# Pairing two turned products, then two score products, in a two-layer attention kernel

## The diff under test

- The pair of products that share the row groups: before, one turned product and one score product; after, first two turned products (maps 0 and 2, then 1 and 3), then the two products of a score unit. In the first layer a score unit now has one map of either half; before, it had two of one half.
- The turned row maxima take a bank of the turned products (`ps_t`), and ScalarE copies them out; before, they took a score slot and VectorE copied them. The second turned output of each group goes into the bank of the sums (`ps_o`); the first sum of the next group waits until it is divided.
- In the second layer the diagonal's mask is no longer added by TensorE: VectorE adds it and takes the minimum in one `tensor_tensor_reduce` for each block of 128.
- Group 0's stacks get memory of their own, shared with buffers of the projection, and are loaded during the last projection chunk. The next loads and the first `set_rows` come in another order.
- In the projection's first chunk, the turning of the input stands before a small weight product, and that product's copy later.

```diff
+FIRST_LOAD = {(PLAIN, 1): 0, (PLAIN, 4): 1}
...
+            def first_load(h):
+
+                if h == 0:
+                    for n in range(PARTS):
+                        sp.wait_ge(q_stored[n], 16 * (NCH // 2) * TILES // PARTS)
+                    sp.wait_ge(resid_stored, 16 * NCH)
+                    sp.wait_ge(turned, NCH * 2 * KT)
+                load_half(sp, first_layer(scr, v0, None), 0, h, first_stack, first_loaded, ones_dram)
...
+                    if unit in FIRST_LOAD and ch + 1 == NCH:
+                        first_load(FIRST_LOAD[unit])
...
+            pe.wait_ge(ident_ready, 1)
+            turn(0, False)
             pe.wait_ge(small_loaded, 48)
...
-            pe.wait_ge(ident_ready, 1)
-            turn(0, False)
             pe.wait_ge(woa_ready, P // D1)
...
+def load_half(sp, lay, g, h, stack, loaded, ones_rows):
+
+    maps = MAPS // lay.tiles
+    base = P // 2 * h
+    for n, (a, c) in enumerate(PASSES):
+        at = slice(base + n * lay.d, base + (n + 1) * lay.d)
...
+        sp.dma_start(f32(stack[at, 0:maps]), q_src.rearrange("(m d) n -> d m n", m=maps)).then_inc(loaded, 16)
+        sp.dma_start(f32(stack[at, MAPS:MAPS + lay.kmaps]),
+                     k_src.rearrange("(m d) n -> d m n", m=lay.kmaps)).then_inc(loaded, 16)
+    if ones_rows is not None:
+        top = base + lay.top_row
+        sp.dma_start(f32(stack[top:top + 2, MAPS:MAPS + lay.kmaps]), ones_rows[:, 0:lay.kmaps]).then_inc(loaded, 16)
...
-        def map_of(g, s, e):
-
-            return PAIRS * (1 - e % 2) + e // 2 if beside_second(g, s) else (e + PAIRS) % MAPS
+        def turned_no(g, s, e):
+
+            rows = min(g + 1 + (s > ROWS_STEP + LAG), GROUPS)
+            return UNITS_T * g + MAPS * s + e + rows
+
+        def rows_no(g):
+            return turned_no(g - 1, ROWS_STEP + LAG, MAPS - 1) + 1 if g else 0
+
+        def map_of(e):
+
+            return PAIRS * (e % 2) + e // 2
...
             sp.dma_start(masks[:], masks_dram).then_inc(masks_loaded, 16)
-            load(0)
             load(1)
             load(2)
+            set_rows(0)
             load(3)
-            set_rows(0)
...
-                mm = nc.tensor.matmul(ps_s[:, bank_s + j, to:to + width], q, k, start=True, stop=diagonal is None)
-                if diagonal is None and j == PAIRS - 1:
+                masked = diagonal is not None and lay.differential
+                mm = nc.tensor.matmul(ps_s[:, bank_s + h, to:to + width], q, k, start=True, stop=not masked)
+                if not masked and h == PAIRS - 1 and part == len(parts) - 1:
                     mm.then_inc(filled, 1)
...
             def turn_rows(g):
 
                 pe.wait_ge(tops_split, g + 1)
-                bank = free_slot()
-                nc.tensor.transpose(ps_s[0:2 * MAPS * QB, bank, 0:P], f32(ntop[:].rearrange("p a m i -> p (a m i)")),
-                                    ident[:]).then_inc(filled, 1)
+                n = rows_no(g)
+                if n >= BANKS:
+                    pe.wait_ge(exped, n - BANKS + 1)
+                nc.tensor.transpose(ps_t[0:2 * MAPS * QB, n % BANKS, 0:P], f32(ntop[:].rearrange("p a m i -> p (a m i)")),
+                                    ident[:]).then_inc(scored_t, 1)
 
             def turn_out(g, c):
 
                 pe.wait_ge(out_read, 2 * g + c + 1)
-                bank = free_slot()
+                bank = ps_o[:] if c else ps_s[:, free_slot()]
...
-            def beside(step, e, unit):
+            def pair(step, n, unit):
 
                 for part in range(2):
-                    if step:
-                        scores_t(*step, e, part)
-                    if unit:
-                        scores(*unit, e % PAIRS, part)
+                    for h in range(PAIRS):
+                        if step:
+                            scores_t(*step, PAIRS * n + h, part)
                     for a in range(2):
-                        if step:
-                            future_masks(*step, e, part, a)
+                        for h in range(PAIRS):
+                            if step:
+                                future_masks(*step, PAIRS * n + h, part, a)
+                for part in range(2):
+                    for h in range(PAIRS):
                         if unit:
-                            score_masks(*unit, e % PAIRS, part, a)
...
+                            scores(*unit, h, part)
                     for a in range(2):
-                        for j in range(PAIRS):
-                            future_masks(*step, PAIRS * n + j, part, a)
-                for j in range(PAIRS):
-                    beside(None, j, unit)
+                        for h in range(PAIRS):
+                            if unit:
+                                score_masks(*unit, h, part, a)
...
             def pv(g, s):
...
-                if s in FIRST_SUM and (g or s):
-                    pe.wait_ge(out_read, 2 * g + FIRST_SUM.index(s))
+                if s == FIRST_SUM[0] and g:
+                    pe.wait_ge(outs_divided, g)
+                if s == FIRST_SUM[1]:
+                    pe.wait_ge(out_read, 2 * g + 1)
...
+            def read_rows(g):
+                n = rows_no(g)
+                act.wait_ge(scored_t, n + 1)
+                if g:
+                    act.wait_ge(rows_set, rows_through(g - 1))
+                nc.scalar.copy(mrow[0:2 * MAPS * QB], ps_t[0:2 * MAPS * QB, n % BANKS, 0:P]).then_inc(exped, 1)
...
             def maxima(g, n):
-                (h, at), par = unit_of(n), g % 2
+                (j, at), par = unit_of(n), g % 2
                 parts, to = BANKS_S[at]
                 bank = next_bank()
-                maps = slice(PAIRS * h, PAIRS * (h + 1))
-                if len(parts) == 1:
+                maps = slice(j, MAPS, PAIRS)
+                if parts[0][4] is not None and not layer_of(g).differential:
+                    for _, _, _, col, diagonal in parts:
+                        if diagonal > col:
+                            segments = (diagonal - col) // P if len(parts) > 1 else 1
+                            nc.vector.tensor_reduce(tops[:, par, maps, to + col // P:to + col // P + segments],
+                                                    ps_s[:, bank:bank + 2, col:diagonal].rearrange("p m (s n) -> p m s n",
+                                                                                                   s=segments),
+                                                    AX.X, ALU.max, negate=True)
+                        for h in range(PAIRS):
+                            block, at = ps_s[:, bank + h, diagonal:diagonal + P], to + (diagonal if len(parts) > 1 else P) // P
+                            low = nc.vector.tensor_tensor_reduce(block, block, mask_b, -1.0, LEAST, ALU.add, ALU.min,
+                                                                 tops[:, par, PAIRS * h + j, at:at + 1])
+                    low.then_inc(freed, 1)
+                elif len(parts) == 1:
...
-            def read_rows(g):
-                bank = next_bank()
-                if g:
-                    dve.wait_ge(rows_set, rows_through(g - 1))
-                nc.vector.tensor_copy(mrow[0:2 * MAPS * QB], ps_s[0:2 * MAPS * QB, bank, 0:P]).then_inc(rows_read, 1)
-                dve.wait_ge(rows_read, g + 1)
-                dve.sem_inc(freed, 1)
...
             def reciprocals(g, c):
-                bank = next_bank()
+                if c:
+                    dve.wait_ge(outs_turned, g + 1)
+                bank = ps_o[:] if c else ps_s[:, next_bank()]
...
-                dve.sem_inc(freed, 1)
+                dve.sem_inc(outs_divided if c else freed, 1)
```

More of the change, by code:

```diff
@@ L99, with project_block @@
 HALF_COLS = 4 * P + 2 * HP
-def project_block(nc, ins, scr, w0, w1, wp, raw0, raw1, v0, v1, ident, neg_lambda, ones_dram, masks_dram):
+def project_block(nc, ins, scr, w0, w1, wp, raw0, raw1, v0, v1, xin, xn, parts, ident, neg_lambda, ones_dram, masks_dram,
+                  first_stack, first_loaded, q_stored):
     with ExitStack() as ctx:
@@ L195, in project_block @@
         plain_lo = sem("plain_lo")
-        q_stored = [sem(f"q_stored{n}") for n in range(PARTS)]
         block = ctx.enter_context(nc.Block())
@@ L279, in tile_store @@
                     dst = dst[b * H + m * P:b * H + (m + 1) * P, :, col:col + CH]
-                sp.dma_start(dst, f32(parts[:, slot])).then_inc(q_stored[slot], 16)
+                sp.dma_start(dst, f32(parts[slot][:])).then_inc(q_stored[slot], 16)
             def h_store(ch, k):
@@ L441, in plain_high @@
                 slot = parts_slot(tile_no(ch, (PLAIN, t)))
-                nc.scalar.copy(parts[:, slot, HI], pj[:, u % PJ]).then_inc(plain_hi, 1)
+                nc.scalar.copy(parts[slot][:, HI], pj[:, u % PJ]).then_inc(plain_hi, 1)
             def rope_high(ch, t):
@@ L447, in rope_high @@
                 slot = parts_slot(tile_no(ch, (ROPE, t)))
```

(123 more changed lines are left out.)

39 lines of the change are left out of this document (15 added, 24 removed).

## The computation

```python
xn = _layernorm(x)
x  = x + attn0(xn) + ffn(xn)

# attn0: 32 heads of 16, 8 key/value heads, rotary q and k, causal
a1 = softmax(q1 @ k1.T * scale + causal);  a2 = softmax(q2 @ k2.T * scale + causal)
attn0 = ((a1 - lam_full * a2) @ v) * (1 - LAMBDA_INIT) @ wo.T

# ffn: 16 heads of 32, causal, on rmsnorm(xn)
mod  = 0.1 * tanh(attention(rmsnorm(xn) * ln1_w) @ A)
h    = rmsnorm(xn) * ln2_w
gate = silu(h @ W_in.T + mod * (h @ A) @ B)
ffn  = xn + gate * (h @ W_up.T) @ W_down.T
```

## The kernel as it stood

| what | value |
|---|---|
| time, median of 3 runs | 2253.98 us (2250.21 to 2255.75) |
| the profiled execution's own time | 2245.81 us |
| its span | 2244.0 us |
| PE (TensorE matmul) busy | 2118.1 us, 94% |
| PEld (TensorE weight load) busy | 1416.1 us, 63% |
| DVE (VectorE) busy | 1427.6 us, 64% |
| ACT (ScalarE) busy | 1016.9 us, 45% |
| POOL (GpSimd) busy | 244.5 us, 11% |
| mean granted TensorE clock | 0.976 of full speed |

### Its profile

One profiled execution on the slowest core, in us unless ns is written; L12 is line 12 of the kernel. 1 busy time (PEld: TensorE's weight loads), 2 busy tenths in 40 slices (PEclk: granted clock), 3 DMA queues, 4 the chain that ended last, 5 costly groups with the idle time before them and its releaser, 6 DMA issues. The chain is left out here.

```text
span 2244.0 us, 40903 instructions
## 1 busy us (share of the span) xinstructions
PE 2118.1 (94%) x16776; PEld 1416.1 (63%) x16776; DVE 1427.6 (64%) x1861; ACT 1016.9 (45%) x1853; POOL 244.5 (11%) x228
## 2 busy tenths in 40 slices
PE   6999969999999999999999999999787999999999
PEld 6888845555555555555555555555475888888887
DVE  7687647877787888788778766665154444443443
ACT  4433314666676677666677655656411101111100
POOL 3464420000000000000000000000001111111111
PEclk9999976999999999999999999999898999999999
DMA  5655481233333333223334535320541000000002
GB/s 212 230 187 196 180 196 28 42 48 49 50 50 49 50 47 45 44 43 45 49 47 85 120 66 121 74 57 9 213 181 38 29 29 28 28 0 28 28 1 75
DMA packets 96136, 173.82 MB, mean 77 GB/s; under 512 B 30808, under 2 KB 43896, under 8 KB 94984
## 3 DMA queue, kind: packets, MB, share of 16 engines
q1 hardware_dynamic: 95968, 171.43, 31.4%
HBM read 108.43 MB, written 61.11 MB: 76 GB/s over the span
## 5 line engine op out<-in xcount | busy, mean ns | idle before, releaser
L1185 ACT ACTIVATE att_probs<-att_scores_t 128x512 f32<-128x512 f32 x1440 | 781.9, 601 | 439.3 <-PE att_scores_t L1094 322.3
L1025 PE MATMUL att_scores<-att_k_stack,att_q_stack 48*128 48x512 f32 (+5 forms) x1920 | 681.7, 420 | 49.6 <-DVE att_neg_tops L1226 19.8
L1078 PE MATMUL att_scores_t<-att_q_stack,att_k_stack 50*128 50x512 f32 (+5 forms) x1920 | 699.1, 423 | 10.6 <-ACT att_probs L1185 9.9
L1223 DVE TENSOR_REDUCE att_neg_tops<-att_scores 128x2 f32<-128x1024 f32 x480 | 564.5, 1220 | 100.1 <-PE att_scores L1025 58.7
L1078 PEld LDWEIGHTS att_scores_t<-att_q_stack,att_k_stack 50*128 50x128 f32 (+1 forms) x1920 | 349.2, 188 | 255.2 <-ACT att_probs L1185 182.0
L1025 PEld LDWEIGHTS att_scores<-att_k_stack,att_q_stack 48*128 48x128 f32 (+1 forms) x1920 | 353.7, 192 | 107.7 <-DVE att_neg_tops L1223 42.5
L1226 DVE TENSOR_REDUCE att_neg_tops<-att_scores 128x8 f32<-128x1024 f32 x240 | 293.4, 1224 | 168.3 <-PE att_scores L1041 166.4
L1132 PE MATMUL att_out<-att_probs,att_v_stack 128*32 128x512 f32 (+3 forms) x3840 | 384.7, 496 | 0.0
L1691 PE MATMUL ps_gate_up<-ht_all,win 128*128 128x512 f32 x1536 | 366.0, 391 | 16.3 <-DVE win L1767 16.3
L1691 PEld LDWEIGHTS ps_gate_up<-ht_all,win 128*128 128x128 f32 x1536 | 289.8, 189 | 76.9 <-issue 16.5
L1041 PE MATMUL att_scores<-att_masks 64*128 64x64 bf16 (+1 forms) x2304 | 295.9, 201 | 0.0
(11 more groups left out here) (134 smaller groups left out, 1606.2 us busy)
## 6 DMA issues: line engine op xcount, KB each, us to landing
q_parts<-q_parts SPq DMA_DIRECT2D x48, 512.0 KB, 2.8
att_q_stack<-q_parts SPq DMA_DIRECT2D x192, 128.0 KB
k_parts<-q_parts SPq DMA_DIRECT2D x24, 512.0 KB, 3.8
att_k_stack<-k_parts SPq DMA_DIRECT2D x192, 64.0 KB
att_q_stack<-q_parts SPq DMA_DIRECT2D x24, 512.0 KB
att_k_stack<-k_parts SPq DMA_DIRECT2D x24, 512.0 KB
h_parts<-ht SPq DMA_DIRECT2D x16, 512.0 KB, 4.5
ht_all<-h_parts SPq DMA_DIRECT2D x2, 4096.0 KB, 24.3
```

The source lines that it names most:

```text
L1025: mm = nc.tensor.matmul(ps_s[:, bank_s + j, to:to + width], q, k, start=True, stop=diagonal is None)
L1078: mm = nc.tensor.matmul(ps_t[:, n % BANKS, to:to + width], k, q, start=True, stop=diagonal is None)
L1185: nc.scalar.activation(probs[:, (NS * g + s) % PROBS, map_of(g, s, e)], ps_t[:, n % BANKS], ACT.Exp, scale=layer_of(g).scale).then_inc(exp ...
L1223: nc.vector.tensor_reduce(tops[:, par, maps, to], ps_s[:, bank:bank + 2], AX.X, ALU.max, negate=True).then_inc(freed, 1)
```

## On the chip

New time over old: 1.0078, so slower.

The changed kernel is 0.8% slower: 2270.27 us (2269.68 to 2270.56, 4 runs) against 2252.14 us of the kernel before on the same chip, a ratio of 1.0078 with a 95% interval of 1.0061 to 1.0096. Its profiled execution has a span of 2268.1 us against 2244.0.

A forecast was written before the change was run, and what follows sets the result against it. No engine was taken to fill a first-layer group (TensorE held up from both sides); TensorE binds the second layer. Gains of 18 + 32 + 22 = 72 us take 2254 to 2182 us, range 2135 to 2228.

The forecast's parts named there:

- the first layer's term: First layer: new pairs win sharing that a one-sided wait breaks; 1 us a group, 32 us over 32 groups.
- The strongest way to end slower: Each group's first sum waits 1.9 us for division, ScalarE starves: 3 us a group, ends near 2310; chance of slower 0.10.
- The start: Before attention: loading group 0 during the last projection chunk saves 14 us of wait, products sharing 4 us; 18 us.
- The second layer: Second layer, TensorE binds: moving 32 masks a group to VectorE saves 3.2 us a group, 25 over eight, 22 counted.

## Looking back

### Why the prediction was wrong

The main cause of the loss is that two score products now stand in TensorE's queue behind a wait for ScalarE. A step, in its plain form, issues four turned products and four score products, in two halves of two and two. There are three banks for turned products, so the fourth must wait until ScalarE has read the first. With the turned products paired, the second pair's first one finds the third bank free and runs alone; its partner waits, and both score products of that half wait behind it. The wait itself is not new: in a step without masks the fourth turned product starts 1.24 us after the first in the old and in the new order. Before, one of those score products came ahead of it and the other ran beside it; now the last one starts at 1.58 us instead of 1.39, and the sum at 1.91 instead of 1.71. A first-layer group went from 29.5 to 31.0 us, which is 44.8 us between the maxima of group 1 and of group 31. Issuing the score products of the second pair ahead of the turned ones, and nothing else, brought a group to 29.1 us and the kernel from 2270.27 to 2208.58 us. Reading only half the columns in each exponential, the order kept, let the fourth turned product start at 1.04 us and brought a group to 29.3 us. With the new order alone in the old kernel a group took 30.9 us and the kernel 2282.98 us. With a turned product again next to a score product, and all else of the change kept, a group took 28.7 us and the kernel 2199.33 us.

Point by point:

- The step that failed is the first layer's term, a gain of 1 us a group and 32 us in all. It rested on the sentence that the new pairs "win no columns; they win only sharing that a one-sided wait breaks". The first half held: the widths were matched already, and with the score products ahead of the wait, pairs of one kind take the same time as mixed pairs in most steps. The second half has the sign wrong. With a turned product next to a score product, a score product could run ahead while the next turned one waited; with two turned products in a pair the wait falls inside the pair and holds all that stands behind it. That two turned products want two of three banks was written down, but was not followed through a step: first pair, banks one and two; second pair, bank three and then bank one, which ScalarE is still reading. The term was a gain of 32 us and measured a loss of 44.8.
- That score products with a free slot did not pass the waiting turned product is seen in the trace: in the step from 657.88 us TensorE idled 0.29 us before the late product (659.13), and the two score products start at 659.13 and 659.47. The Trainium skill, "TensorE: Matmul & The Clock Gate", section "The mechanism" of Part 3, says that matmuls start and end in program order, without reordering; this trace agrees, in the three starts just given.
- The strongest way to end slower, near 2310 us, counted 3 us a group for the wait of the first sum for the division (1.9 us) and for ScalarE starving meanwhile. That wait measured 0.29 us, and the step that holds it is 0.46 us shorter than before (1.58 against 2.04). The moved turned output is one way to that gain: with it and mixed partners the step took 1.61 us. The new order is another: alone in the old kernel, the output still in a score slot, it gave 1.47. So the outcome fell on this rival's side for another reason than the one it gave.
- The start was forecast at 18 us, 14 for the wait and 4 for products that share, and gave 13.0 us at the first turned maxima, of which 8.0 were left one group later. The wait for the first group's rows went, but the load of the masks (landed at 313 us) took its place, so the first score product came only 6.7 us earlier (313.06 against 319.73); the other 6.3 us came between it and the turned maxima, where two products now run side by side. Then the first interval between turned maxima took 39.6 us instead of 34.5, 5.1 more, where later groups grew by 1.5. The granted clock was 0.50 between 360 and 370 us in both kernels, so what the earlier start won was partly run at the lower level of 1.2 GHz.
- The second layer was forecast at 22 us, from 0.10 us for each of 32 masks, 3.2 us a group, and gave 15.1 (from the maxima of group 31 to those of group 39), 1.9 us a group, in the direction expected. Not all of it comes from the masks: with the new order alone in the old kernel, its masks still on TensorE, the layer took 4.7 us less. What the masks alone are worth no run shows. Nor does TensorE alone bind there: with half of each exponential left out a group took 33.2 us, against 34.3 in the changed kernel.
- In sum, by spans: 8.0 us won at the start, 44.8 lost in the first layer, 15.1 won in the second, and 2.4 us lost behind it that I did not follow up: 24.1 us. The medians of the runs differ by 18.1.

### What to carry to other kernels

When two instructions are to run side by side on one in-order engine, follow each one's buffer through a whole round of the buffers: with three banks and pairs, every other pair is split by the bank's reader. Put the work of another kind, whose buffers are free, ahead of the instruction that must wait, or pair across kinds, so that the wait has something to hide behind. Here a step was 0.22 to 0.39 us longer where two score products stood behind the wait than where they were paired across kinds, though the product that waits started no later. A change of several parts is best timed in parts: here all the rest of the change, with the old kind of partners in the first layer, took 52 us off the kernel before (2199.33 against 2251.28 us), and one of the parts hid all of it.

### What the runs showed that I had not expected

The granted clock came back at different moments of the same work. The window from 360 to 370 us (busy us and counts of PE, PEld, DVE, ACT and POOL, then the granted clock, DMA share, GB/s), of the kernel after:

```profile
360.00:370.00 10.00, 10.00 (x84) 5.34 (x80) 4.72 (x5) 4.83 (x9) 0.00 (x0) 0.50 0.01 2
```

The same window of the kernel that is the changed one but for its partners, a turned product next to a score product again in the first layer:

```profile
360.00:370.00 10.00, 10.00 (x125) 5.55 (x125) 8.14 (x13) 7.20 (x15) 0.00 (x0) 0.99 0.01 2
```

TensorE stood still for 10 us before attention in the kernel after, and its clock was then 0.50 (1.2 GHz) through this window; with the old partners, behind a like standstill, it was 0.99 (2.4 GHz) in it. From the first group's turned maxima to the second's it took 33.5 us with the old partners and 39.6 after, 6.1 us apart, where later groups differ by 2.2; the 3.9 us beyond that, of 71 us between the two kernels, fall into the stretch in which the clocks differ. Why the clock rose earlier there is open: both show TensorE busy throughout the window.
